# A graph kernel of four message passes: the third pass half by one-hot products, its tiles in pairs, edge arrays loaded by lines

### Which function is being tuned?

```python
edge_index = jnp.stack([src, dst])
h = relu(layernorm(x)); x = x + L0(h, ..., edge_weight1, src, dst, edge_type_16)   # 16 relations
h = relu(layernorm(x)); x = x + L1(h, edge_index, edge_weight, W, b)               # Chebyshev, K = 3
h = relu(layernorm(x)); x = x + L2(h, ..., src, dst, edge_type_86)                 # 86 relations, attention
h = relu(layernorm(x)); x = x + L3(h, src, dst)                                    # mean of neighbours
# L1:
def prop(v):
    return jax.ops.segment_sum(w_hat[:, None] * v[src], dst, num_segments=n)
Tx1 = prop(Tx0)
Tx2 = 2.0 * prop(Tx1) - Tx0
out = relu(Tx0 @ W[0] + Tx1 @ W[1] + Tx2 @ W[2] + b)
```

### Which lines change?

- Pass 2 does 26 blocks of 4 groups by one-hot products, as pass 1, with 104 gathered groups in place of 208. Sorted blocks and gathered groups alternate along the edges (before, the sorted blocks came first).
- Tiles are normalised and their table rows built in pairs, the two tiles on two halves of the partitions. A pair's table rows are built in four pieces, one after each batch's `send`; at two places of a block's eight batches a pair can be normalised. ScalarE issues the stores of the table, where SyncE did.
- The three splitting steps of a batch (weigh, rest, last part) are spread over three batches in passes 1 and 2: `pick` runs two batches ahead of `send`.
- A block's sums of pass 2 go to another PSUM bank and are added in three parts.
- The edge arrays are loaded by lines of 1,024 edges, turned on TensorE between the quads of the first table and copied by VectorE; before, each was one load with runs of 8 edges.
- The sums are cleared by ScalarE while the blocks of the pass before are normalised; before, VectorE cleared them.

```diff
-BLOCKS = {1: 26, 4: 34}
+BLOCKS = {1: 26, 2: 26, 4: 34}
-HIDDEN = {1: {1: 0, 3: 1, 5: 2, 7: 3}, 4: {1: 0, 5: 1}}
+HIDDEN = {1: {0: 0, 2: 1, 4: 2, 6: 3}, 4: {1: 0, 5: 1}}
+HIDDEN[2] = HIDDEN[1]
-GROUPS = [NG, NG - PG[1], NG, NG, NG - PG[4]]
+GROUPS = [NG, NG - PG[1], NG - PG[2], NG, NG - PG[4]]
+PIECES = [(0, 11), (11, 11), (22, 11), (33, 10)]
+PAIRS = NT // 2
-BANKS = 4
+BANKS = 3
...
# TensorE, passes 1 and 2
                 def pick(i, e, q):
                     b0, n = BATCHES[q]
+                    if s < 4 and q > 1:
+                        pe.wait_ge(s_wgh, (BEFORE[h] * NBATCH + q - 1) + i * NBATCH)
+                        carry_wait(pe)
...
+                def pick_weighed(i):
+                    pick(i, 0, 0)
+                    pick(i, 0, 1)
+                    for q in range(NBATCH):
+                        if q + 2 < NBATCH:
+                            pick(i, 0, q + 2)
+                        if q in HIDDEN[s]:
+                            multiply_group(s, i, HIDDEN[s][q])
+                        if s == 1:
+                            own_products(4 * i + q // 2) if q % 2 else turn_own(4 * i + q // 2)
+                        send(i, 0, q)
+                        if s == 2:
+                            next_piece(pe, q % 4, made, built, build_piece)
+                            if q in (3, 7):
+                                next_pair(pe, (i * TURN if q == 3 else i * TURN + TURN), made, norm_pair)
...
+            def build_piece(t, h):
...
+                for j, a, at, r, n in piece_rounds(h):
+                    pe.wait_ge(s_copied, t * BUILT + max(0, j - BANKS + 1) + 1)
+                    nc.tensor.matmul(made_banks[j % BANKS][:, 0:n * PAIR], ht[half[a], :],
+                                     w2f[half[a], 2 * r:2 * (r + n), :].rearrange("p r c -> p (r c)"),
                                      start=True, stop=True).then_inc(s_round, 1)
...
-            sum_edges(2)
-            table_products(NT - 1)
+            turn_own_rows()
+            pick_and_sum(2, 1)
...
# VectorE, passes 1 and 2
+                def pick_weighed(i):
+                    start = start_block(i, i * NBK)
+                    compare_sources(i, 0)
+                    for q in range(NBATCH + 2):
+                        if q + 1 < NBATCH:
+                            compare_sources(i, q + 1)
+                        if q < NBATCH:
+                            (b0, n), b = BATCHES[q], q % 2
+                            dve.wait_ge(s_got, count(i, q, 3))
+                            carry_wait(dve)
+                            V.tensor_tensor(by_tile(weighed[b][:, 0:n * D]), whole_rows(b)[:, 0:n, :],
+                                            slot_ew[:, bass.ds(i * NBK + b0, n)].unsqueeze(2).to_broadcast([P, n, D]), ALU.mult).then_inc(s_wgh, 1)
+                        if 0 < q <= NBATCH:
+                            compare_targets(i, q - 1)
+                        dve.drain()
+                        if 0 < q <= NBATCH:
+                            n, b = BATCHES[q - 1][1], (q - 1) % 2
+                            dve.wait_ge(s_high, count(i, q, 0))
+                            V.tensor_tensor(by_tile(rest[b][:, 0:n * D]), by_tile(weighed[b][:, 0:n * D]),
+                                            slot_rows[b][:, 0:n, 0:D], ALU.subtract).then_inc(s_rest, 1)
+                        if q > 1:
+                            n, b = BATCHES[q - 2][1], q % 2
+                            dve.wait_ge(s_mid, count(i, q, -1))
+                            V.tensor_tensor(slot_rows[b][:, 0:n, 2 * D:SPLIT], by_tile(rest[b][:, 0:n * D]),
+                                            slot_rows[b][:, 0:n, D:2 * D], ALU.subtract).then_inc(s_slot, 1)
+                        if q - 1 in HIDDEN[s]:
+                            weigh_group(s, i, HIDDEN[s][q - 1])
+                        if q - 2 in HIDDEN[s]:
+                            add_group(s, i, HIDDEN[s][q - 2])
+                        if s == 2 and q == 5:
+                            next_pair(dve, i * TURN, made, norm_pair)
+                    add_block(i, NBATCH - 1, start)
+                    if s == 2:
+                        next_pair(dve, i * TURN + TURN, made, norm_pair)
...
# SyncE, loads of the edge arrays
+            def edge_lines(to, a, done):
+
+                for h in range(2):
+                    for r0, r1 in ((0, 96), (96, HG - h)):
+                        sp.dma_start(to[r0:r1, h, :],
+                                     a[(h * HG + r0) * GROUP:(h * HG + r1) * GROUP].rearrange("(p n) -> p n", n=GROUP)).then_inc(done, 16)
...
# ScalarE
+            def clear_turned(n, i, rows):
+
+                act.wait_ge(s_turned, TURNED[0 if n == 1 else 3] + i + 1)
+                at = slice(i * BT * P, SW if i == NB - 1 else (i + 1) * BT * P)
+                nc.scalar.copy(big[0:rows, at], zero[0:rows, 0:1].to_broadcast([rows, at.stop - at.start]))
```

More of the change, by code:

```diff
@@ L214, in gnn_kernel @@
         stat = sb("stat", [P, 3, 4, BT])
-        hst = sb("hst", [P, 2 * D])
-        ht = sb("ht", [D + 1, P])
-        sums_t = sb("sums_t", [P, P])
+        hst = sb("hst", [P, P])
+        ht = sb("ht", [P, P])
+        sums_t = sb("sums_t", [P, 2 * P])
         t0buf = [flat[:, j * 4 * R0 * D:(j + 1) * 4 * R0 * D] for j in range(2)]
[L219 to L225, removed]
+        hst4, ht4 = sums_t[:, 0:P], [mem_a[:, j * P:(j + 1) * P] for j in range(2)]
+        ht2 = sums_t[0:2 * D, 0:P]
+        tsq = sb("tsq", [P, 2 * D])
+        tcent = sb("tcent", [P, 2 * D])
+        tmean = sb("tmean", [P, 2])
+        tdev = sb("tdev", [P, 2])
+        iota_i = arena[:, 2752:2752 + P].bitcast(I32)
         iota = sb("iota", [P, P])
@@ L455, in bounds_of_group, with pairs_whole @@
             return start.with_bounds(min_val=0, max_val=N - 1), more
[L457 to L462, removed]
-            with eng.If(now > before):
-                with eng.Fori(before, now) as t:
-                    step(t)
[L466 to L472, removed]
+        def pairs_whole(eng, g):
+            return eng.value_load(whole[0:1, bass.ds(g, 1)], min_val=0, max_val=PAIRS)
@@ new lines, in next_pair, with next_piece @@
+        def next_pair(eng, g, done, step):
+            now = pairs_whole(eng, g)
+            before = eng.snap(done, min_val=0, max_val=PAIRS)
+            with eng.If(now > before):
+                step(eng.snap(done, min_val=0, max_val=PAIRS - 1))
+                eng.reg_add(done, done, 1)
+        def next_piece(eng, h, made, built, step):
+            before = eng.snap(built, min_val=0, max_val=PAIRS)
+            with eng.If(eng.snap(made, min_val=0, max_val=PAIRS) > before):
+                step(eng.snap(built, min_val=0, max_val=PAIRS - 1), h)
+                if h == len(PIECES) - 1:
+                    eng.reg_add(built, built, 1)
@@ new lines, in each_left_pair, with piece_rounds, gathered @@
+        def each_left_pair(eng, done, step):
+            before = eng.snap(done, min_val=0, max_val=PAIRS)
+            with eng.If(before < PAIRS):
+                with eng.Fori(before, PAIRS) as t:
+                    step(t)
+        def piece_rounds(h):
+            r0, n = PIECES[h]
+            return [(4 * h + 2 * j + a, a, j0, r0 + j0, m) for j, (j0, m) in enumerate(((0, 7), (7, n - 7))) for a in range(2)]
+        def gathered(s, i, k):
+            return i * SLOTS + k if s in (0, 3) else i * TURN + (SBG + k)
@@ new lines, in sorted_column, with irregular_groups @@
+        def sorted_column(i, e, b):
+            first = 0 if 2 * b <= HALVES else SBG - TURN * (HALVES - SECOND)
+            return (2 * TURN * CH) * i + (e * TURN + first) * CH
+        def irregular_groups(eng, s):
+            with eng.Fori(0, HALVES) as i:
+                with eng.Fori(0, SBG) as k:
+                    yield i * SBG + k, i * TURN + k
+            if BLOCKS[s] > HALVES:
+                with eng.Fori(HALVES, BLOCKS[s]) as i:
+                    with eng.Fori(0, SBG) as k:
+                        yield i * SBG + k, i * TURN + (k + SBG - TURN * (HALVES - SECOND))
@@ L580, in _ @@
             spread_lows(0)
-            sp.wait_ge(sums[1]["all_added"], 1)
+            store_nodes(1, 1, lambda i: ubuf[1][i])
+            spread_lows(1)
+            sp.wait_ge(s_from, BEFORE[2] * NBATCH + RING)
             edge_array(idx_a, et86, s_et86)
[L583 to L594, removed]
             store_nodes(3, 3, lambda i: cols(H, i, D))
-            spread_lows(1)
+            spread_lows(2)
             for i in range(NB):
@@ L736, in lay_out_rows @@
                 if s == 0:
[L737 to L747, removed]
+                    for a, b in SORT_PARTS:
+                        with act.Fori(a, b) as i:
+                            for e in range(2):
+                                for j in range(SORT):
+                                    c, k = divmod(e * SORT + j, SLOTS)
+                                    lay_out_next(s, 3 * i + c, k)
```

(194 more changed lines are left out.)

458 lines of the change are left out of this document (251 added, 207 removed).

### What did one profiled run look like?

One profiled execution on the slowest core, in us unless ns is written; L12 is line 12 of the kernel. 1 busy time (PEld: TensorE's weight loads), 2 busy tenths in 40 slices (PEclk: granted clock), 3 DMA queues, 4 the chain that ended last, 5 costly groups with the idle time before them and its releaser, 6 DMA issues.

```text
span 8667.2 us, 148639 instructions
## 1 busy us (share of the span) xinstructions
PE 5488.0 (63%) x36704; PEld 4269.6 (49%) x36705; DVE 4184.6 (48%) x13562; ACT 2474.9 (29%) x7662; POOL 6225.8 (72%) x6409
## 2 busy tenths in 40 slices
PE   3333333333377777677777777777777777786777
PEld 1222222232266666444444444467777777775666
DVE  2555555565577777222222222244444444448886
ACT  3444444444222222122222222221121211112221
POOL 0777777777577777677777777767777777766775
PEclk9665555555567676555555555555555555557887
DMA  9000000000122221333333333321111111113332
GB/s 155 14 14 14 14 14 14 14 14 14 24 51 50 50 50 45 74 112 113 113 113 113 113 113 113 113 62 41 41 41 41 41 41 41 41 35 75 86 86 64
DMA packets 563919, 515.64 MB, mean 59 GB/s; under 512 B 358580, under 2 KB 498900, under 8 KB 538580
## 3 DMA queue, kind: packets, MB, share of 16 engines
q1 hardware_dynamic: 358756, 350.87, 13.5%
q0 software_dynamic: 204912, 162.46, 10.3%
HBM read 266.21 MB, written 246.66 MB: 59 GB/s over the span
## 4 chain that ended last, share of the span: by engine, by line
POOL 54%; issue 23%; DVE 8%; PE 7%; DVEq 4%; DMA 2%; SPq 1%; POOLq 1%; ACT 0%; ACTq 0%
POOL arena L621 54%; DVE tbuf L1550 4%; PE ps_agg L946 2%; DVE tbuf L1544 2%; PE ps_t L1069 2%; SPq L487 1%; DMA arena<-table,ibuf 1%; PE ps_wide L1056 1%; DMA arena<-nodes,ibuf 1%; DVE msg L1570 1%; DMA table<-tbuf 1%; PE ps_t L1205 1%; DVEq L1567 1%; DVEq L453 0%; DVEq L1313 0%
## 5 line engine op out<-in xcount | busy, mean ns | idle before, releaser
L621 POOL DMA_INDIRECT arena<-table,ibuf x3328 | 3156.7, 949 | 1171.1 <-issue 1043.6
L621 POOL DMA_INDIRECT arena<-nodes,ibuf x3072 | 3066.5, 998 | 1138.6 <-issue 915.4
L946 PE MATMUL ps_agg<-mem_a,arena 128*32 128x80 f32 (+1 forms) x4736 | 644.4, 324 | 777.6 <-DVEq L1313 771.4
L946 PE MATMUL ps_agg<-mem_b,arena 128*32 128x80 f32 (+1 forms) x4736 | 601.4, 309 | 695.0 <-DVEq L1313 683.4
L946 PEld LDWEIGHTS ps_agg<-mem_a,arena 128*32 128x32 f32 (+1 forms) x4736 | 565.2, 165 | 871.8 <-DVEq L1313 806.9
L1125 PE MATMUL ps_wide<-w2f,ht 33*128 33x462 f32 (+1 forms) x1372 | 972.9, 899 | 0.0
L946 PEld LDWEIGHTS ps_agg<-mem_b,arena 128*32 128x32 f32 (+1 forms) x4736 | 524.3, 156 | 774.5 <-DVEq L1313 731.2
L1336 DVE TENSOR_TENSOR big<-big,ps_agg 32x80 f32 (+1 forms) x592 | 138.5, 234 | 1395.0 <-PE ps_agg L946 1343.4
L1125 PEld LDWEIGHTS ps_wide<-w2f,ht 33*128 33x128 f32 x1372 | 440.8, 330 | 550.4 <-issue 507.9
L1550 DVE TENSOR_SCALAR tbuf<-iota,at_f 128x256 bf16<-128x256 bf16 x2940 | 646.1, 299 | 9.8 <-issue 9.8
L1306 DVE TENSOR_TENSOR arena<-arena,ew_s 128x256 f32<-128x256 f32 x520 | 222.6, 428 | 835.3 <-DMA arena<-nodes,ibuf 419.1
(11 more groups left out here) (329 smaller groups left out, 9303.9 us busy)
## 6 DMA issues: line engine op xcount, KB each, us to landing
table<-tbuf SPq DMA_DIRECT2D x98, 1089.0 KB, 4.2
table<-tbuf SPq DMA_DIRECT2D x98, 1039.5 KB, 4.0
idx_a<-lows_d SPq DMA_DIRECT2D x300, 192.0 KB
arena<-table,ibuf POOLq DMA_INDIRECT x3328, 2.4
arena<-nodes,ibuf POOLq DMA_INDIRECT x3072
table<-tbuf SPq DMA_DIRECT2D x25, 1024.0 KB, 4.5
tbuf<-lows_d SPq DMA_DIRECT2D x120, 192.0 KB
idx_a<-lows_d SPq DMA_DIRECT2D x60, 224.0 KB
```

Source lines behind the costliest of these rows:

```text
L621: nc.gpsimd.indirect_dma_start(out=INTO[s][:, k, c, 0:WIDTH[s]], out_offset=None, in_=TABLE[s], in_offset=bass.IndirectOffsetOnAxis(ap=ibu ...
L946: last = nc.tensor.matmul(ps_agg[ROW0[s]:ROW0[s] + CHN[s], 0:WIN], narrow[:, k, c, 0:CHN[s]], onehots[b][:, c, :], start=(c == 0), stop=(c ...
```

### What were the times without the change?

| | us |
|---|---|
| Median of 3 runs (8668.47 to 8673.22) | 8672.26 |
| Profiled execution: its own time | 8668.98 |
| Profiled execution: span of the core | 8667.2 |
| GpSimd busy (72% of the span) | 6225.8 |
| TensorE matmul busy (63%) | 5488.0 |
| VectorE busy (48%) | 4184.6 |
| ScalarE busy (29%) | 2474.9 |
| First gather starts at | 200.9 |
| Share of GpSimd's gathers (line 621) in the chain that ended last | 54% |

### What did the forecast say?

The prediction took pass 2 to be bound by a ring of TensorE and VectorE steps in each batch in place of GpSimd's gathers: 8,672 + 190 - 75 = 8,790 us, range 8,300 to 9,080.

### Did it help?

Slower: a run takes 1.3% more time than it did.

| | before | changed |
|---|---|---|
| Median of 6 runs, us | 8672.49 | 8783.95 (8766.25 to 8806.83) |
| Ratio, 95% interval | 1 | 1.0132 [1.0116, 1.0148] |
| Profiled execution: span, us | 8667.2 | 8783.4 |
| GpSimd busy, us | 6225.8 | 5403.3 |
| TensorE matmul busy, us | 5488.0 | 5334.9 |

A forecast was written before the change was run, and what follows sets the result against it.

The forecast's parts named there:

- Gathers cease to bound pass 2: Pass 2: half of GpSimd's row gathers go, and what is left needs some 1,080 us, against 2,160 us for the pass before.
- A batch of 9.2 us, from TensorE's pick, send and piece and 2.8 us of VectorE: Pass 2: pick 1.2, send 1.2, compares 1.4, weighing, splitting and hops 1.4, piece 4.1 us; 208 batches take 1,910 us.
- A norm of 5.5 us for each pair, in which TensorE waits: Pass 2: each pair's norm is a serial chain over three engines, adding an estimated 49 x 5.5 = 270 us.
- The clock of 0.6 and not 1.0: TensorE in pass 2: clock about 0.6, between 0.69 in the second pass and 0.50 in the third, giving a 4.1 us piece.
- The way to 8,340 us: Rival in pass 2: denser mix gives TensorE full clock, piece 2.6 us, batch about 7, pass some 1,900; faster had 0.42.
- Pass 2 190 us longer: Pass 2: 1,910 us of batches, 270 of norms, 170 of splitting, turning rows and last pairs: 2,350 us, 190 more.
- 75 us back at the start and from the cleared sums, pass 1 within 30 us: Gathers start perhaps 50 us earlier than 200.9, sums cleared off VectorE give 25; pass 1 keeps its gather bound within some 30.

### Why the time came out as predicted

**The main cause.** The kernel is slower because in pass 2 TensorE and VectorE work in turn: a batch's pick, its weighing, the comparison of targets, the split, the send and a piece of the table follow each other in one ring, most of all in every second batch, where TensorE has no gathered group to do between pick and send. A batch takes 7.3 to 8.8 us in it, and pass 2 grew from 2,219.8 to 2,361.4 us although half of its gathers were gone. Moving one step, VectorE's weighing, behind the split, so that a send no longer waits for the pick ahead of it, took 252 us off pass 2, 185 of them idle time of TensorE, and brought the kernel to 8,490.5 us, 2.0% under the kernel before. So pass 2 in its new form, with half its gathers exchanged for sorted blocks, can be 110 us shorter than the old one, and the order in which the split chain was spread cost more than that.

**Gathers cease to bound pass 2.** Right: GpSimd fell from 76% to 35% busy there, and 547 us of 1,000 are waits for VectorE to free a buffer.

**A batch of 9.2 us, from TensorE's pick, send and piece and 2.8 us of VectorE.** The mechanism is shown by the run with VectorE's weighing moved behind the split. The terms as given add up to 9.3. The size was near: the median from one send to the next is 8.8 us. With all pairs put behind the blocks that median was 5.0 us, so a piece adds 3.8 us to a batch, where 4.1 was forecast. Two errors nearly cancel in this. The piece was priced at 5.0 us at the half clock, from products of single tiles; with the pairs by themselves, at a clock of 0.50, TensorE was busy 639 us with the 196 pieces, 3.3 us each, since the products of a pair's two tiles run at the same time. And a piece is more than its products, which the forecast left out: with every product of a piece cut to 66 columns the kernel gained only 120 us, since TensorE then waits for ScalarE's copies.

**A norm of 5.5 us for each pair, in which TensorE waits.** Under-sized: TensorE's two waits of a norm are (79.9 + 83.6) / 22 = 7.4 us a pair, 49 x 7.4 = 364 us against 270. With VectorE's weighing moved they are TensorE's largest waits in the pass, 179 us of 1,000.

**The clock of 0.6 and not 1.0.** Right, 0.58. The way to 8,340 us needed the denser mix to lift the clock; it did not come. The clock was 0.50 where the pairs ran alone, with TensorE busy 735 us of 1,200 in float32 products, and 0.69 in pass 1, where bf16 picks and sends are the larger part. But cutting float32 columns did not lift it: with the products of a piece at 66 columns it was 0.55, and TensorE busy 531 us of 1,000. What in the work holds the clock down is not shown.

**Pass 2 190 us longer.** This is the term that was mis-sized: 142 us. The new pass was forecast at 2,350 us with its ends and took 2,361, but the old one was put at 2,160, from gather to gather, without the 47 us ahead of its first gather; by equal marks it took 2,219.8. That the new pass came within 11 us is luck too: its norms were put 94 us too low, so the rest of it was put too high by about as much.

**75 us back at the start and from the cleared sums, pass 1 within 30 us.** With the edge arrays loaded by lines the first gather came at 140.0 us and not at 200.9: 61 us and not 50. The clearing on ScalarE gave some 30 us and not 25: from the last gather of pass 0 to the first of pass 1 are 56.0 us and not 69.5, and in pass 4 the first gather follows the turning of the sums after 53.1 us and not 69.8. But pass 1 lost 21 us to the same ring (33 us came back when the weighing was moved), and pass 4 ended 20 us longer, its loop 36, which was not forecast. The total, 8,784 against 8,790, is so near because these misses cancel: 48 us too much in pass 2 and 16 us too little given back, against 66 us by which passes 0, 1 and 4 were longer beside that (8, 21 and 36).

**What stays open.** Pass 4's loop became 36 us longer between its first gather and the turning of its sums; the section on the hardware has a trace of it, and no run isolates it. The price of the norm's waits was read from the trace and not taken away by a run; what the loads by lines and the clearing gave was read from the traces as well.

### What carries over to other kernels?

When work is spread over pipeline steps, write down for each wait which earlier instruction of the other engine's queue it implies; a step that runs two batches ahead still makes a ring if the consumer's queue has it in front of the older batch's release. Price new work in an in-order queue by what stands behind it, not by the idle share of the engine: TensorE had idle time in pass 2, and of the 1,200 us that the pairs take by themselves 1,002 were added all the same. And compare passes by the same marks before and after; a gather-to-gather time beside an end-to-end time cost this forecast 60 us of its main term.

### What did the runs show of the hardware?

The changed program reloads instructions inside its loops. The profile's queue of instruction loads (packets, MB, share) was before and is after:

```profile
q14 instruction: 219, 1.79, 0.1%
```

```profile
q14 instruction: 524, 4.29, 0.2%
```

From 3,700 to 5,500 us of the changed kernel alone there are 208 packets, some ten for each turn of the loop over blocks; before, three or four lie in each of passes 1, 2 and 4. With them comes a wait of VectorE before a turn's first instruction. In pass 4, before and after (us, times, longest):

```profile
DVE at_f L1579 <- issue: 12.9, 34, 0.6
```

```profile
DVE at_f L1725 <- issue: 53.2, 33, 3.3
```

That is 40 us, about what pass 4's loop lost; in the changed kernel's pass 2 the same wait is 60.3 us in 21 turns. In its pass 1, from 2,500 to 3,300 us, there are no such packets, and the wait is 0.6 us at most. The Trainium skill, "Advanced Engine Details and Errata", section "ISA Cache", gives the instruction store of an engine other than TensorE as 32 KB in two parts of 256 instructions. The reloads fit that a longer loop body no longer stays in it, but no run here changed the length of a loop alone.

Loading the edge arrays in runs of 8 edges had kept SyncE busy for 14 to 22 us for each of five arrays (L487), and the table's stores behind it in the queue were issued only then. From the chain of the kernel before:

```profile
75.25 22.04 SPq L487
97.64 4.40 DMA table<-tbuf
111.57 16.66 SPq L487
```

By lines of 4 KB those stretches, 43% of the chain up to the first gather, are gone from it; the largest parts of what is left are TensorE's products for the first table (27%) and the landings of its stores (19%).

TensorE worked on two float32 products at once where their rows lay on different halves of the partitions: a pair's products of 33 rows and 462 columns start in the same moment and take 0.97 to 1.13 us each. At a clock of 0.50 the table's products kept it busy 639 us in pairs (all pairs behind the blocks), against 972.9 us tile by tile.

The Trainium skill, "TensorE: Matmul & The Clock Gate", section "What's actually happening", says that activity releases the engine's throttle. In pass 2 of the kernel before, the trace shows no release: the clock was 0.50 with TensorE busy 747 of 1,000 us, 457 of them in the table's float32 products of 33 rows. Why is not shown.
